# A layer with 32 experts: one gather of four moved under the last experts, an addition moved to the shared expert, and two stage starts rearranged

## The chip, the cores and the metric

One core of a Trainium2 chip runs the whole kernel. The metric is the device time of one execution in microseconds (us). TensorE (PE in the profile) multiplies; VectorE (DVE), ScalarE (ACT) and GpSimd (POOL) do the elementwise work; SyncE (SP) only issues transfers. POOL issues transfers too, among them the indirect ones, which take a row number for each of 128 partitions from a table.

## The reference

Input x is 2 batches of 1024 tokens with 512 features, so T = 2048 tokens. The layer is attention (16 heads of 32, causal), a layer norm, a mixture of experts with one shared expert, and a second layer norm. Cut to what matters:

```python
x = layernorm(x + attention(x, w_qkv, w_out))
logits = x @ router_w.T                                   # 32 experts
scores = sqrt(softplus(logits))
idx = top_k(scores + expert_bias, 4)
share = scores[idx] / (sum(scores[idx]) + 1e-20)
ffn = clamped_swiglu(x, shared_weights)
for e in 32 experts:
    ffn += share_of[e][:, None] * clamped_swiglu(x, weights[e])
return layernorm(x + ffn)
```

The four chosen experts of a token are added up, so their order among themselves does not matter.

## The kernel before, in words

The program is a row of stages, each a block with an instruction list for every engine; a block ends when all engines have come to its end. Inside a block the lists run freely and wait for each other through semaphores. A product in fp32 is done as three matmuls on values split into a high and a low part (`hi`, `lo`).

- **project** (L114): the query, key and value projections. SP loads the query third of the weights (`w_raw`, 1 MB) and four groups of 512 tokens (`x_raw`, 1 MB each), one transfer for each. ACT makes `w_hi`, DVE `w_lo`; then for the first group ACT makes `x_hi` in four chunks (`c`) and DVE `x_lo`. PE begins when all of `w_lo` and the first chunk of `x_lo` are there.
- **attend**: POOL and DVE set constants (`setup`): `mask`, `ident`, `ident_b`, `vs`, `zeros` and others on POOL; on DVE, when POOL's are done, the running denominators `rd` and a row of ones in each of the 8 buffers of the ring `ks`, then `mx2`. SP meanwhile loads pieces of queries and keys (`qs`, `ks`). PE waits for all of `setup` and then computes the score pieces of 9 groups (`LEAD`), three groups for each of the heads 0 to 2, before the main loop.
- **mix**: output projection, layer norm 1 and router logits. It leaves `x1_all`, the normed tokens, in SBUF.
- **route**: DVE finds each token's top four experts; `idx_f` holds their numbers by falling score, `hot` their one-hot rows, `slots` the row of each (token, choice) in the sorted list. Every expert's rows are padded to whole tiles of 128; there are 96 tiles, the first 16 of them the shared expert's, in token order.
- **experts** (L1075): POOL first scatters the tokens into `xs` by `slots` (64 indirect transfers, L1150). PE meanwhile runs the shared expert on tiles 0 to 15. Then SP, which waits for all the scatters, loads the sorted tiles `xt`, and PE, ACT and DVE run tiles 16 to 95, expert by expert. For each expert ACT makes the high half of its weights and POOL the low half (`low`, L1138), and POOL loads the next weights. ACT copies each result out of PSUM (`take_y`, L1241) into a two-tile buffer `y`, and SP stores it to `ys` in DRAM (L1182). `w_raw` is a ring of three weight buffers of 128x3072. Tiles that no expert uses are filled with zeros by POOL after its scatters (L1159).
- **combine** (L1426): token tiles in pairs, four tile buffers. For each tile SP loads the shared expert's row (`yh`, L1464), POOL gathers the four experts' rows (`yr`, L1475, 64 in all). DVE computes z = x1 + yh (L1515), adds share times row four times (L1521), takes mean and variance (L1525, L1528), ACT scales (L1489), SP stores (L1462). POOL gathers into a buffer again when the tile four before it has had its four additions.

In these inputs the last three experts (numbers 29 to 31) own tiles 91 to 95. A token has four different experts, so the lowest of the four numbers is at most 28.

Of the kernel before, what the change touches and what calls it, by code (L numbers as in the profile page):

```python
# [27 lines left out]
P = 128  # L28
# [3 lines left out]
T = B * S  # L32
# [81 lines left out]
def project(nc, xT, w_qkv, q_hi, q_lo, k_hi, k_lo, v_all):  # L114

    with ExitStack() as ctx:
# [11 lines left out]
        x_in = [m.sem(f"x_in{s}") for s in range(2)]  # L128
# [14 lines left out]
        def _(sp):  # L143
            for n in range(4):
                sp.sem_inc(stored[n], 32)
            for n in range(3):
                sp.dma_start(w_raw[:, :, n * D:(n + 1) * D], w_v[:, :, n * D:(n + 1) * D]).then_inc(w_in[n], 16)
                if n != 1:
                    s = n // 2
                    sp.dma_start(x_raw[:, s], xT_v[:, :, s * G:(s + 1) * G]).then_inc(x_in[s], 16)  # L150
            for s in range(2):
                sp.wait_ge(x_in[s], 16)
                sp.dma_start(x_raw[:, 2 + s], xT_v[:, :, (2 + s) * G:(3 + s) * G]).then_inc(x_in[s], 16)
# [14 lines left out]
        def _(act):  # L168
            act.wait_ge(w_in[0], 16)
            act.activation(w_hi[:, :, 0:D], w_raw[:, :, 0:D], ACT.Copy).then_inc(w_high, 1)  # L170
            with act.Fori(0, B) as b:
                for s in range(2):
                    g = 2 * b + s
                    act.wait_ge(x_in[s], 16 * b + 16)
                    act.wait_ge(made, NO * (g + 1))
                    for c in range(DC):
                        act.activation(x_hi[:, s:s + 1, c], x_raw[:, bass.ds(g, 1), c], ACT.Copy).then_inc(x_high, 1)
# [7 lines left out]
        def _(dve):  # L185
            dve.sem_inc(low, 4)

            dve.wait_ge(w_high, 1)
            dve.tensor_tensor(w_lo[:, :, 0:D], w_raw[:, :, 0:D], f32(w_hi[:, :, 0:D]), ALU.subtract).then_inc(w_low, 1)
# [125 lines left out]
def attend(nc, q_hi, q_lo, k_hi, k_lo, v_all, kept, ident, w_out, router_wT, xs_zero):  # L315
# [3 lines left out]
    with ExitStack() as ctx:  # L319
# [7 lines left out]
        SETUP = 11 + RING + 2 + 2  # L327
# [37 lines left out]
        setup = m_.sem("setup")  # L365
# [70 lines left out]
        def _(pool):  # L436
            pool.memset(zeros[:], 0.0).then_inc(setup, 1)
            pool.memset(ident[:], 0.0).then_inc(setup, 1)
            pool.memset(mask[:], 0.0).then_inc(setup, 1)
            pool.memset(ident_b[:], 0.0).then_inc(setup, 1)  # L440
            pool.memset(f32(kept.r_hi[:]), 0.0).then_inc(setup, 1)
            pool.memset(f32(kept.r_lo[:]), 0.0).then_inc(setup, 1)
            for p in range(2):
                pool.memset(vs[p][:, :, :, HD:], 1.0).then_inc(setup, 1)
            pool.wait_ge(setup, 8)
            for one in (ident, ident_b):
                pool.affine_select(out=one[:], in_=one[:], compare_op=ALU.not_equal, fill=1.0, base=0,
                                   pattern=[[-1, P]], channel_multiplier=1).then_inc(setup, 1)
            pool.affine_select(out=mask[:], in_=mask[:], compare_op=ALU.is_ge, fill=NEG, base=0,
                               pattern=[[-1, P]], channel_multiplier=1).then_inc(setup, 1)  # L450
# [100 lines left out]
        def _(dve):  # L551
            dve.wait_ge(setup, 11)
            for g in range(2):
                dve.memset(kept.rd[g][:], 1.0).then_inc(setup, 1)
            for r in range(RING):
                dve.memset(f32(ks[r][3 * HD:3 * HD + 1, :]), 1.0).then_inc(setup, 1)
            for p in range(2):
                dve.memset(mx2[p][:], NEG).then_inc(setup, 1)  # L558
            dve.wait_ge(setup, SETUP)
# [17 lines left out]
        def _(pe):  # L577
# [269 lines left out]
def route(nc, x1_all, logits, bias, xs_shared, slots, score, hot, starts, tile_q, weights, bufs):  # L847
# [5 lines left out]
    with ExitStack() as ctx:  # L853
# [5 lines left out]
        idx_f = m.sb("idx_f", [P, NT, TOPK])  # L859
        iota_i = m.sb("iota_i", [P, E], I32)  # L860
# [80 lines left out]
        def _(dve):  # L941
# [62 lines left out]
            dve.wait_ge(did, steps())  # L1004
# [70 lines left out]
def experts(nc, weights, bufs, x1_all, slots, xs, ys, ident, starts, tile_q, tile_expert, ends):  # L1075


    with ExitStack() as ctx:
# [47 lines left out]
        def half(n, size):  # L1126

            return bass.ds((n % 2) * size, size)
# [469 lines left out]
```

## Time and profile before

| | us |
|---|---|
| median of 3 runs | 1256.8 (1254.87 to 1259.94) |
| the profiled execution | 1257.82 |
| its span in the profile | 1256.2 |
| PE busy | 1030.3 (82% of the span) |
| POOL busy / DVE busy / ACT busy | 527.3 / 635.1 / 500.0 |

The profiled execution's own time is 1.6 us longer than its span, and 1.0 us above the median. A busy share is an average over stages with different limits: what an edit in one stage does is to be read from that stage's rows.

### The profile page before, as it was taken

The page shows a single profiled execution, that of the slowest core. Times are in us where ns is not written, and L with a number is a line of the kernel's source. Part 1 is how long each engine was busy: PE and PEld are TensorE (multiplying, and loading weights), DVE is VectorE, ACT ScalarE, POOL GpSimd, SP SyncE. Part 2 cuts the span into 40 slices and gives each one's busy share as a digit, 9 for nine tenths or more (in the row PEclk, how much of TensorE's full clock was granted, in tenths as well). Part 3 has the DMA queues.
Part 4 walks back from the last instruction along what each step waited for, and adds up shares of the span by engine and source line. Part 5 has one row for each costly group of instructions (what it writes and reads, how often), then busy time and mean ns, then how long its engine had stood idle before and what let it go on. Part 6 is the DMA issues. An engine that isn't in the chain of part 4 may idle for free. (4 is left out here: it accounts for less than half of the span.)

```text
span 1256.2 us, 19743 instructions
## 1 busy us (share of the span) xinstructions
PE 1030.3 (82%) x5066; PEld 748.5 (60%) x5067; DVE 635.1 (51%) x1263; ACT 500.0 (40%) x934; POOL 527.3 (42%) x451
## 2 busy tenths in 40 slices
PE   6999769999999999989348959999999999996000
PEld 5777635554545555478236848787778878884000
DVE  3333285666656666157674424444443444444587
ACT  2111104554454444622322424655465565542111
POOL 4000103224423332323027784557575674432774
PEclk9999958999999999989658979999999999998555
DMA  8332481566666655450549877676676676433796
GB/s 317 118 114 111 143 203 60 160 165 171 175 169 163 175 163 145 121 177 1 185 186 351 316 273 256 232 266 244 221 254 217 249 264 248 159 109 119 237 299 214
DMA packets 105765, 243.36 MB, mean 194 GB/s; under 512 B 23792, under 2 KB 24048, under 8 KB 101488
## 3 DMA queue, kind: packets, MB, share of 16 engines
q1 hardware_dynamic: 89856, 157.29, 39.7%
q0 software_dynamic: 15856, 85.47, 19.4%
q8 instruction: 21, 0.34, 0.1%
q14 instruction: 32, 0.26, 0.1%
HBM read 140.59 MB, written 97.65 MB: 190 GB/s over the span
## 5 line engine op out<-in xcount | busy, mean ns | idle before, releaser
L1138 POOL TENSOR_TENSOR expert_w_lo<-w_raw,expert_w_hi 128x3072 fp32r<-128x3072 f32 x31 | 211.3, 6817 | 151.7 <-ACT expert_w_hi L1218 151.7
L566 DVE TENSOR_REDUCE mx<-ps_s 128x1 f32<-128x512 f32 (+3 forms) x384 | 197.0, 551 | 115.2 <-PE ps_s L589 87.8
L523 ACT ACTIVATE probs<-ps_st 128x512 f32<-128x512 f32 (+1 forms) x320 | 156.7, 552 | 176.9 <-PE ps_st L609 176.7
L105 PE MATMUL ps_gu<-expert_w_hi,xT_hi 128*128 (+1 forms) x384 | 152.5, 397 | 10.0 <-DVE xT_lo L1290 6.4
L464 POOL TENSOR_SCALAR_AFFINE_SELECT probs<-probs 128x256 f32<-128x256 f32 x128 | 51.2, 408 | 257.5 <-ACT probs L523 255.8
L589 PE MATMUL ps_s<-ks,qs 96*128 96x512 f32 (+3 forms) x384 | 142.8, 396 | 16.3 <-DVE mx L558 15.1
L1296 DVE TENSOR_SCALAR gu<-ps_gu 128x512 f32<-128x512 f32 x96 | 66.3, 691 | 173.0 <-PE ps_gu L105 173.0
L105 PE MATMUL ps_gu<-expert_w_hi,xT_lo 128*128 (+1 forms) x384 | 151.4, 394 | 0.0
L105 PE MATMUL ps_gu<-expert_w_lo,xT_hi 128*128 (+1 forms) x384 | 151.3, 394 | 0.0
L630 PE MATMUL ps_o<-probs,vs 128*64 128x512 f32 (+3 forms) x768 | 147.0, 504 | 0.0
L609 PE MATMUL ps_st<-qs,ks 97*128 97x512 f32 (+3 forms) x384 | 136.9, 394 | 1.3 <-ACT probs L523 1.3
L1229 ACT ACTIVATE ps_gu<-gu (+1 forms) x96 | 37.2, 387 | 204.3 <-DVE gu L1296 204.3
L589 PEld LDWEIGHTS ps_s<-ks,qs 96*128 96x128 f32 x384 | 78.8, 206 | 31.2 <-DVE mx L558 15.5
L1218 ACT ACTIVATE expert_w_hi<-w_raw 128x3072 fp32r<-128x3072 f32 x31 | 85.8, 2766 | 22.6 <-PE ps_e L105 22.6
L1300 DVE TENSOR_TENSOR h<-ps_gu,gu 128x256 f32<-128x256 f32 x96 | 40.8, 425 | 104.7 <-ACT ps_gu L1229 104.7
L609 PEld LDWEIGHTS ps_st<-qs,ks 97*128 97x128 f32 x384 | 70.8, 196 | 36.1 <-issue 29.1
L1150 POOL DMA_INDIRECT xs<-x_all,slots x64 | 67.4, 1053 | 55.6 <-issue 55.6
L105 PEld LDWEIGHTS ps_gu<-expert_w_hi,xT_hi 128*128 128x128 f32 x384 | 73.4, 191 | 28.0 <-issue 10.9
L105 PE MATMUL ps_e<-expert_w_hi,hT_hi 128*128 x192 | 84.3, 439 | 5.0 <-DVE hT_lo L1306 4.8
L1475 POOL DMA_INDIRECT yr<-ys,slots x64 | 67.2, 1050 | 42.7 <-PEq L1428 23.5
L105 PEld LDWEIGHTS ps_gu<-expert_w_hi,xT_lo 128*128 128x128 f32 x384 | 73.2, 191 | 15.6
L105 PEld LDWEIGHTS ps_gu<-expert_w_lo,xT_hi 128*128 128x128 f32 x384 | 73.4, 191 | 15.1
(189 smaller groups left out, 1835.4 us busy)
## 6 DMA issues: line engine op xcount, KB each, us to landing
w_raw<-in_weights_dram POOLq DMA_DIRECT2D x30, 1536.0 KB, 7.0
xs<-zeros SPq DMA_DIRECT2D x32, 784.0 KB
xt<-xs SPq DMA_DIRECT2D x98, 256.0 KB, 3.5
ys<-y SPq DMA_DIRECT2D x96, 256.0 KB
qs<-q_hi SPq DMA_DIRECT2D x64, 128.0 KB, 3.2
ks<-k_hi SPq DMA_DIRECT2D x64, 128.0 KB, 3.4
w_raw<-in_weights_dram SPq DMA_DIRECT2D x3, 1536.0 KB, 17.4
ys<-zeros_e POOLq DMA_DIRECT2D x9, 512.0 KB, 8.5
```

The costliest lines, as they stand in the source:

```text
L105: mm = pe.matmul(out, l, r, start=(first and n == 0), stop=(last and n == len(pairs) - 1))
L464: pool.affine_select(out=at, in_=at, compare_op=ALU.is_ge, fill=0.0, base=0, pattern=[[0, 2], [1, P]], channel_multiplier=-1).then_inc(mas ...
L523: act.activation(probs[x][k % 3][:, lo:lo + n], ps_st[u % 3][:, 0:n], ACT.Exp).then_inc(exp_done, 1)
L566: dve.tensor_reduce(out, ps_s[n % 3][:, 0:w], AX.X, ALU.max).then_inc(s_taken, 1)
L589: mm = pe.matmul(bank[:, 0:w], qs[i % RING][0:3 * HD, t * P:(t + 1) * P], ks[i % RING][0:3 * HD, k0:k0 + w], start=True, stop=not diag, sk ...
L609: mm = pe.matmul(ps_st[u % 3][:, at:at + w], ks[i % RING][:, kb * P:(kb + 1) * P], qs[i % RING][:, q0:q0 + w], start=True, stop=True)
L630: mm = pe.matmul(ps_o[g][x * W:(x + 1) * W, q0:q0 + w], vs[m % 2][:, kb, x, :], probs[x][k % 3][:, col:col + w], start=(kb == 0), stop=(k ...
L1138: pool.tensor_tensor(w_lo[:, slot[q]], w_raw[q % RAW][:], f32(w_hi[:, slot[q]]), ALU.subtract).then_inc(w_low, 1)
L1150: pool.indirect_dma_start(xs, bass.IndirectOffsetOnAxis(ap=slots[:, t, k:k + 1], axis=0), x1_all[:, t, :], None).then_inc(sent, 16)
L1218: act.activation(w_hi[:, slot[q]], w_raw[q % RAW][:], ACT.Copy).then_inc(w_high, 1)
L1296: dve.tensor_scalar(gu[:, both], ps_gu[:, both], ALPHA, -ALPHA, ALU.min, ALU.max).then_inc(clipped, 1)
L1475: pool.indirect_dma_start(yr[p][:, k, :], None, ys_rows, bass.IndirectOffsetOnAxis(ap=slots[:, t, k:k + 1], axis=0)).then_inc(gathered[p], 16)
```

## The change

Four things are edited.

1. In **project** the query third of the weights and every token group are loaded in four chunks, each with its own semaphore (`w_first`, `x_in[s][c]`). ACT and DVE split the weights chunk by chunk, and PE waits for chunk c of both only before its first products with c.
2. In **attend** POOL makes `mask`, `ident_b` and `ident` first and PE waits for these alone (`marks`) before the 9 leading groups. The rows of ones in `ks` and `rd` move from DVE to POOL, behind the marks; PE waits for `setup` after the leading groups.
3. In **route** four small DVE instructions reorder each token's four experts so that choice 0 is the lowest numbered. In **experts**, POOL issues the 16 gathers of choice 0 (`least`) after its last `low`, into the weight ring `w_raw`, when all tiles below `done` (here 91) are stored. The zero fill now starts at tile pair `done // 2`, so it covers 12 pairs in place of 9, and SP waits for it before it stores the pairs from `early` on. **combine** gathers only choices 1 to 3 (48 gathers), and its first multiply-add reads `least(t)` and `yh`.
4. In **experts** DVE adds `x1_all` while it takes the shared expert's tiles 0 to 13 out of PSUM (`add_x`, 128x512), in place of ACT's copy; **combine** keeps that addition for tiles 14 and 15 only.

```diff
@@ project, sync / scalar / vector / tensor
-            for n in range(3):
-                sp.dma_start(w_raw[:, :, n * D:(n + 1) * D], w_v[:, :, n * D:(n + 1) * D]).then_inc(w_in[n], 16)
...
+            for c in range(DC):
+                sp.dma_start(w_raw[:, c, 0:D], w_v[:, c, 0:D]).then_inc(w_first[c], 16)
+            for c in range(DC):
+                load_x(0, c)
+            for n in range(1, 3):
                 sp.dma_start(w_raw[:, :, n * D:(n + 1) * D], w_v[:, :, n * D:(n + 1) * D]).then_inc(w_in[n], 16)
...
-            act.wait_ge(w_in[0], 16)
-            act.activation(w_hi[:, :, 0:D], w_raw[:, :, 0:D], ACT.Copy).then_inc(w_high, 1)
+            for c in range(DC):
+                act.wait_ge(w_first[c], 16)
+                act.activation(w_hi[:, c, 0:D], w_raw[:, c, 0:D], ACT.Copy).then_inc(w_high, 1)
...
-            pe.wait_ge(w_low, 1)
...
                             if o == 0:
+                                pe.wait_ge(w_low, c + 1)
                                 pe.wait_ge(x_low, DC * g + c + 1)
@@ attend, tensor
-            pe.wait_ge(setup, SETUP)
+            pe.wait_ge(marks, 6)
             for grp in range(LEAD):
...
+            pe.wait_ge(setup, SETUP)
@@ route, vector
+            four = idx_f[:].rearrange("p t (r o) -> p t r o", o=2)
+            for o, op in enumerate((ALU.min, ALU.max)):
+                dve.tensor_tensor(halves[:, :, o, :], four[:, :, :, 0], four[:, :, :, 1], op).then_inc(did, 1)
...
+            for o, op in enumerate((ALU.min, ALU.max)):
+                dve.tensor_tensor(four[:, :, :, o], halves[:, :, :, 0], halves[:, :, :, 1], op).then_inc(did, 1)
@@ experts, gpsimd
-            with pool.Fori(last + 1, TILES_MAX // 2 + 1) as j:
+            with pool.Fori(done // 2, TILES_MAX // 2 + 1) as j:
...
             for q in range(2, NQ):
                 low(q)
...
+            pool.wait_ge(w_low, NQ)
+            for p in range(2):
+                out = value(pool, ((done + (1 - p)) // 2) * 16 + 16)
+                pool.wait_ge(zeroed, 1)
+                pool.wait_ge(y_out[p], out)
+            for t in range(NT):
+                pool.indirect_dma_start(least(t), None, ys,
+                                        bass.IndirectOffsetOnAxis(ap=slots[:, t, 0:1], axis=0)).then_inc(least_in, 16)
@@ experts, vector
+            def add_x(n, p):
+                dve.wait_ge(y_done, n + 3)
+                dve.wait_ge(y_free, n + 3)
+                at = slice(p * D, (p + 1) * D)
+                dve.tensor_tensor(y[:, at], ps_y[:, at], x1_all[:, n, :] if isinstance(n, int) else x1_all[:, bass.ds(n, 1), :],
+                                  ALU.add).then_inc(y_taken, 1)
@@ combine, gpsimd / vector
-                for k in range(TOPK):
-                    pool.indirect_dma_start(yr[p][:, k, :], None, ys_rows,
+                for k in range(1, TOPK):
+                    pool.indirect_dma_start(yr[p][:, k - 1, :], None, ys_rows,
...
+            dve.wait_ge(least_in, 16 * NT)
...
-                    dve.tensor_tensor(z[p][:], x1_all[:, t, :], yh[p][:], ALU.add).then_inc(step[u], 1)
+                    if t >= ADDED:
+                        dve.tensor_tensor(yh[p][:], x1_all[:, t, :], yh[p][:], ALU.add).then_inc(share, 1)
```

How the instructions move on three engines. First SP at the start of project, where `w_raw` are weights and `x_raw` tokens; before:

```order
L147 DMA w_raw<-in_w_qkv_dram 128x4x512
L150 DMA x_raw<-in_xT_dram 128x4x512
L147 DMA w_raw<-in_w_qkv_dram 128x4x512 x2
L150 DMA x_raw<-in_xT_dram 128x4x512
L153 DMA x_raw<-in_xT_dram 128x4x512 x2
```

and of the change:

```order
L152 DMA w_raw<-in_w_qkv_dram 128x512 x4
L148 DMA x_raw<-in_xT_dram 128x512 x4
L156 DMA w_raw<-in_w_qkv_dram 128x4x512 x2
L148 DMA x_raw<-in_xT_dram 128x512 x12
L163 UNCONDITIONAL_BRANCH
```

The first weights and the first tokens keep their place at the head, in eight transfers of 256 KB in place of two of 1 MB; the key and value weights follow.

Second, POOL at the start of attend; before, with DVE waiting for the last of these before it sets `rd` and `ks`:

```order
L437 MEMSET zeros 128x512
L438 MEMSET ident 128x128
L439 MEMSET mask 128x128
L440 MEMSET ident_b 128x128
L441 MEMSET rw_hi 128x512
L442 MEMSET rw_lo 128x512
L444 MEMSET vs 128x16x32 x2
L447 ISA
L447 AFFINE_SELECT ident<-ident 128x128
L447 AFFINE_SELECT ident_b<-ident_b 128x128
L449 AFFINE_SELECT mask<-mask 128x128
```

and of the change:

```order
L450 MEMSET mask 128x128
L450 MEMSET ident_b 128x128
L450 MEMSET ident 128x128
L452 ISA
L452 AFFINE_SELECT mask<-mask 128x128
L455 AFFINE_SELECT ident_b<-ident_b 128x128
L455 AFFINE_SELECT ident<-ident 128x128
L459 MEMSET ks 1x1024 x8
L462 MEMSET vs 128x16x32 x2
L463 MEMSET zeros 128x512
L464 MEMSET rw_hi 128x512
L465 MEMSET rw_lo 128x512
```

The six instructions that PE waits for now stand first; the eight `ks` rows have come over from DVE and stand behind them, and two memsets of `rd` follow the last row shown.

Third, POOL at the end of experts and in combine; before:

```order
L1133 DMA w_raw<-in_weights_dram 128x3072
L1138 TENSOR_TENSOR expert_w_lo<-w_raw,expert_w_hi 128x3072 x3
L94 REGISTER_ALU
L1078 UNCONDITIONAL_BRANCH
L1468 UNCONDITIONAL_BRANCH
L1475 DMA yr<-ys,slots 128x512 x64
```

and of the change, where the two rows L94 are the waits for the stored tiles:

```order
L1171 TENSOR_TENSOR expert_w_lo<-w_raw,expert_w_hi 128x3072 x3
L94 ISA x2
L1202 DMA w_raw<-ys,slots 128x512 x16
L1106 UNCONDITIONAL_BRANCH
L1539 UNCONDITIONAL_BRANCH
L1546 DMA yr<-ys,slots 128x512 x48
```

Sixteen of the 64 gathers have moved from combine to the end of experts' POOL list.

## Rows read from the trace of the kernel before

**Rows 1.** Windows: busy us of each engine (instructions), clock, DMA share, GB/s.

```profile
4.00:6.00 2.00, 0.00 (x0) 0.00 (x0) 0.00 (x0) 0.00 (x0) 0.00 (x0) 1.00 1.04 397
...
1152.00:1256.20 104.20, 0.00 (x0) 0.00 (x0) 73.80 (x151) 17.46 (x34) 67.17 (x64) 0.51 0.77 246
...
1206.00:1211.00 5.00, 0.00 (x0) 0.00 (x0) 4.75 (x13) 2.00 (x4) 3.78 (x5) 0.50 1.00 373
```

**Rows 2.** Timeline, project: start, duration, engine, line, [idle before <-releaser].

```profile
6.40 1.91 ACT L170 ACTIVATE w_hi<-w_raw 128x2048 fp32r<-128x2048 f32 x1 [4.17 <-DMA w_raw<-in_w_qkv_dram]
8.34 2.29 DVE L189 TENSOR_TENSOR w_lo<-w_raw,w_hi 128x2048 fp32r<-128x2048 f32 x1 [8.34 <-ACT w_hi L170]
...
11.29 0.79 PE L105 MATMUL acc_qkv<-x_hi,w_hi 128*128 128x512 f32 x1 [11.29 <-DVE x_lo L195]
...
17.00 0.63 PE L105 MATMUL acc_qkv<-x_lo,w_hi 128*128 128x512 f32 x1
...
17.93 0.39 PE L105 MATMUL acc_qkv<-x_lo,w_hi 128*128 128x512 f32 x1
```

**Rows 3.** Timeline, start of attend.

```profile
153.43 1.01 POOL L444 MEMSET vs<- 128x512 f32 x2
...
155.16 0.30 POOL L449 TENSOR_SCALAR_AFFINE_SELECT mask<-mask 128x128 bf16<-128x128 bf16 x1
...
164.44 0.91 DVE L556 MEMSET ks<- 1x1024 f32 x1 [0.16 <-issue]
...
165.56 0.90 PE L589 MATMUL ps_s<-ks,qs 96*128 96x512 f32 x2 [15.07 <-DVE mx L558]
...
173.42 0.38 PE L597 MATMUL ps_s<-ident,mx 128*8 128x128 f32 x1 [0.98 <-DVE mx L572]
```

**Rows 4.** Landing of the ks loads that SP issued at 153.87 and at 159.43.

```profile
DMA to landing us min/median/max: 3.2/3.2/3.2
...
DMA to landing us min/median/max: 4.8/4.8/4.8
```

**Rows 5.** Timeline, route and the first routed tiles of experts.

```profile
638.35 0.19 DVE L1033 TENSOR_TENSOR scan<-scan 128x31 f32<-128x31 f32 x1
...
737.92 7.48 POOL L1159 DMA_DIRECT2D ys<-zeros_e  x9 [0.88 <-POOL zeros_e L1153]
...
742.36 1.11 PE L1361 MATMUL ps_x<-ident,xt 128*128 128x128 f32 x4 [14.85 <-DMA xt<-xs]
...
772.24 2.76 ACT L1218 ACTIVATE expert_w_hi<-w_raw 128x3072 fp32r<-128x3072 f32 x1
```

**Rows 6.** Timeline, end of experts.

```profile
1125.42 6.81 POOL L1138 TENSOR_TENSOR expert_w_lo<-w_raw,expert_w_hi 128x3072 fp32r<-128x3072 f32 x1 [12.21 <-ACT expert_w_hi L1218]
...
1132.38 0.34 SPq L1182 DMA_DIRECT2D ys<-y  x1
...
1138.59 14.12 SPq L1182 DMA_DIRECT2D ys<-y  x5
```

**Rows 7.** Timeline, combine.

```profile
1155.01 2.29 DVE L1495 TENSOR_TENSOR picked<-hot,score 128x2048 f32<-128x2048 f32 x1
1155.68 2.52 POOL L1475 DMA_INDIRECT yr<-ys,slots  x1 [23.46 <-PEq L1428]
...
1187.33 1.29 DVE L1515 TENSOR_TENSOR z<-x_all,yh 128x512 f32<-128x512 f32 x2
...
1215.64 1.02 POOL L1475 DMA_INDIRECT yr<-ys,slots  x1 [0.31 <-issue]
...
1241.12 0.95 POOL L1475 DMA_INDIRECT yr<-ys,slots  x1 [0.30 <-issue]
...
1245.33 4.73 DVE L1521 SCALAR_TENSOR_TENSOR z<-yr,shares,z 128x512 f32<-128x512 f32 x7 [1.88 <-DMA yr<-ys,slots]
```

**Rows 8.** Landing of the gathers yr issued from 1176 to 1240.

```profile
DMA to landing us min/median/max: 3.5/4.6/6.5
```

**Rows 9.** Landing of the shared rows yh issued from 1176 to 1240.

```profile
DMA to landing us min/median/max: 4.1/5.5/7.2
```

More of the change, by code:

```diff
@@ L186, in _ @@
             dve.sem_inc(low, 4)
-            dve.wait_ge(w_high, 1)
-            dve.tensor_tensor(w_lo[:, :, 0:D], w_raw[:, :, 0:D], f32(w_hi[:, :, 0:D]), ALU.subtract).then_inc(w_low, 1)
+            for c in range(DC):
+                dve.wait_ge(w_high, c + 1)
+                dve.tensor_tensor(w_lo[:, c, 0:D], w_raw[:, c, 0:D], f32(w_hi[:, c, 0:D]), ALU.subtract).then_inc(w_low, 1)
             with dve.Fori(0, B) as b:
@@ L551, in _ @@
         def _(dve):
[L552 to L556, printed above, removed]
             for p in range(2):
-                dve.memset(mx2[p][:], NEG).then_inc(setup, 1)
-            dve.wait_ge(setup, SETUP)
+                dve.memset(mx2[p][:], NEG).then_inc(mx2_made, 1)
+            dve.wait_ge(mx2_made, 2)
             for i in range(NH):
@@ L1065, with __init__ @@
 class ExpertBuffers:
-    def __init__(self, m):
-        self.w_raw = [m.sb(f"w_raw{r}", [P, WCOLS]) for r in range(RAW)]
+    def __init__(self, m, w_raw):
+        self.w_raw = w_raw
         self.w_hi = m.sb("expert_w_hi", [P, WB * WCOLS], F32R)
@@ L1072, in __init__, with experts @@
         self.xt = m.sb("xt", [P, 2 * D])
-def experts(nc, weights, bufs, x1_all, slots, xs, ys, ident, starts, tile_q, tile_expert, ends):
+def experts(nc, weights, bufs, x1_all, slots, xs, ys, ident, starts, tile_q, tile_expert, ends, least, least_in):
     with ExitStack() as ctx:
@@ L1192, in _ @@
                 load(n + 2, n % 2)
-            with sp.Fori(2, NT // 2 - 1) as j:
-                pair(j)
+            with sp.Fori(0, NT // 2 - 3) as i:
+                pair(i)
             sp.wait_ge(x_in[0], 16)
@@ L1241, in take_y, with tiles @@
                 act.activation(y[:, half(n, D)], ps_y[:, half(n, D)], ACT.Copy).then_inc(y_taken, 1)
-            def tiles(first, end):
+            def tiles(first, end, take=True):
                 with act.Fori(first, end) as n:
@@ L1344, in _ @@
                     h_part(2 * j + (1 - p), 1 - p)
+                    if added[1 - p]:
+                        add_x(2 * j - p, p)
+            pair(0, (False, True))
+            with dve.Fori(1, ADDED // 2) as j:
+                pair(j, (True, True))
+            pair(ADDED // 2, (True, False))
+            with dve.Fori(ADDED // 2 + 1, last) as j:
+                pair(j, (False, False))
             gated_product(2 * last + 1, 1)
@@ L1423, in _, with combine @@
                 down(2 * last + t, t, q[t])
-def combine(nc, x1_all, ys_shared, ys_rows, slots, score, hot, out):
+def combine(nc, x1_all, ys_shared, ys_rows, slots, score, hot, least, least_in, out):
     with ExitStack() as ctx:
@@ L1561, in build @@
             mix(nc, kept, x, ident, x1_all, logits)
+        w_raw = [m.sb(f"w_raw{r}", [P, WCOLS]) for r in range(RAW)]
+        least_in = m.sem("least_in")
+        least = lambda t: w_raw[t // (WCOLS // D)][:, t % (WCOLS // D) * D:(t % (WCOLS // D) + 1) * D]
         with ExitStack() as inner:
-            bufs = ExpertBuffers(Mem(nc, inner))
+            bufs = ExpertBuffers(Mem(nc, inner), w_raw)
             route(nc, x1_all, logits, bias, xs[0:T, :], slots, score, hot, starts, tile_q, weights, bufs)
-            experts(nc, weights, bufs, x1_all, slots, xs, ys, ident, starts, tile_q, tile_expert, ends)
-        combine(nc, x1_all, ys[0:T, :], ys, slots, score, hot, out)
+            experts(nc, weights, bufs, x1_all, slots, xs, ys, ident, starts, tile_q, tile_expert, ends, least, least_in)
+        combine(nc, x1_all, ys[0:T, :], ys, slots, score, hot, least, least_in, out)
 def lay_out(gate, up, down):
```

132 lines of the change are left out of this document (81 added, 51 removed).

## The prediction

> **What bounds the kernel now.** The page's busy shares come first, and they mislead: PE is busy for 82% of the span, but none of the four edits touches PE's work. They touch stretches in which PE stands still, so each is read from the windows and timelines of its own stretch.
>
> In project PE's first matmul comes at 11.29, released by DVE's x_lo; before that lie the landing of the whole weight third at 6.40, ACT's 1.91 for w_hi, and DVE's w_lo from 8.34 for 2.29 [rows 2]. The reader is to see a chain of whole-array steps, although the transfers before it run at 397 GB/s [rows 1].
>
> At the start of attend PE is idle for 15.07 until 165.56, released by the last of DVE's constants (mx). The masks that its first products need end at 155.16 + 0.30 = 155.46; what follows is mainly DVE's eight ks rows at 0.91 + 0.16 each, of which the last starts at 164.44 [rows 3].
>
> In route and at the first routed tile, PE waits 14.85 until 742.36 for a load of sorted tokens, which waits for the scatters [rows 5].
>
> In combine PE does nothing; DVE is busy for 73.80 and POOL for 67.17 of 104.20 us [rows 1]. POOL's column hides its issue gaps of 0.30 behind each gather. Its 64 gathers run from 1155.68 to 1241.12 + 0.95 = 1242.07; without the first (2.52) that is 83.87/63 = 1.33 each, and DVE's multiply-adds wait for a gather at the end [rows 7]. So POOL's issue rate bounds combine, and DVE is not far behind.
>
> **Project.** At 397 GB/s [rows 1] a chunk of 262 KB takes 0.66 us. The last weight chunk lands at 6.40 as now, the first three 0.66 apart before it, from 4.4. A quarter of ACT's and DVE's whole-array instructions is about 0.5 and 0.6 [rows 2], so w_lo is finished at about 6.4 + 0.5 + 0.6 + a hand-over of 0.2 = 7.7. The first x chunk lands 0.66 after the last weight chunk, at 7.1, and takes ACT and DVE 0.6 + 0.7 more: PE starts at about 8.45, against 11.29, a gain of **2.8**. The remaining x chunks come 0.66 apart, while PE needs 12 matmuls of 0.43 start to start for each output, 3 for a chunk, so PE is not starved. If small transfers land later by one chunk, 2.0 is left; if x_hi overlaps better, 3.5.
>
> **Attend.** POOL needs six short instructions before the marks are done; its longer list before needed until 155.46 [rows 3], so about 153.4 after the change. What is late next is the loads: the 9 leading groups need the first three heads' qs and ks. The ks load of 159.43 needs 4.8 to land [rows 4], at 164.2, and it belongs to the third head. One head's work takes about (173.42 - 165.56) = 7.9 us with its turn [rows 3]; starting at about 157.2, when the first head's last piece has landed (issued at 153.87, 3.2 to land [rows 4]), heads 1 and 2 are wanted at 165.1 and 173.0, after they land. PE starts 165.56 - 157.2 = **8.3** earlier. The moved memsets must then be done before 157.2 + 3 x 7.9 = 180.9. POOL's price for a 1x1024 memset isn't in the trace; nearest are its vs memsets, 0.5 each for 128x512 [rows 3], and DVE's own 0.91. By the first bound the setup ends near 162, by the second near 166, and at 2 us each near 174: all before 180.9, so the move costs nothing, and it would cost only beyond 2.8 us each. Range of the term: 4.5 (the loads reach the group 4 us late) to 8.5.
>
> **Route.** Four DVE instructions on 128x32 values, nearest row the scan's 0.19 plus a hand-over of 0.03 [rows 5]: 0.9 at most, 0.5 if the pairs overlap. They precede the slots and so the scatters, and so the 742.36: a loss of **0.7**, in full.
>
> **Shared tiles.** add_x moves 14 additions from ACT to DVE (the nearest row is combine's own, 1.29 for two [rows 7]), inside the stretch where PE ends idle for 14.85 [rows 5]. That idle time is the cover: DVE would have to be late by 14.85 in all before it moves 742.36, and 14 x 0.65 = 9.0 is less even if none overlaps. Cost 0.
>
> **Zero fill.** Nine issues take 7.48 [rows 5], so three more take 2.5. Behind them on POOL stands low(2), which was to start at 745.4, and low(2) is needed only by expert 1, whose weights follow four tiles of expert 0; ACT starts the next weight split at 772.24 [rows 5]. The delay is covered by over 15 us. The 1.5 MB written beside the first loads cost about 0.3 (0 to 1): **0.3** lost.
>
> **Gathers under the last experts.** The last low ends at 1125.42 + 6.81 = 1132.23; the last tile that the gathers need is stored from 1132.38 on, so they start at about 1134.6, with an estimated 2.2 for the store (the quickest gather needs 3.5 [rows 8]). Sixteen at 0.95 to 1.02 + 0.30 take 20.3: about 1155. The last stores of the others end at 1138.59 + 14.12 = 1152.7, and combine began at 1155.01 [rows 6, 7]. So the block ends 0.3 to 0.8 later, 0.6 taken, and nearly all of 16 gathers is hidden.
>
> **Combine.** POOL: start 1156.3, 2.52 for the first and 47 x 1.33 = 62.5: the last is issued at 1220.4 and lands 4.2 later, as before (1241.12 to 1245.33 [rows 7]). Behind the last landing stood 1256.2 - 1245.33 = 10.87 with seven multiply-adds; one choice fewer leaves five, 1.35 less. End by POOL's rate: 1234.1. DVE: 73.80 busy [rows 1] minus 14 additions of 0.645 (1.29 a pair, [rows 7]) is 64.8, which with waits for ACT ends no later. DMA: a pair of tiles moves 6 gathers, 2 yh and 2 stores of 262 KB, 2.62 MB; at 373 GB/s with a share of 1.00 [rows 1] that is 7.0 us, against POOL's 6 x 1.33 = 8.0. All three lie within 1 us a pair, so they will meet: yr lands after 3.5 to 6.5 and yh after up to 7.2 [rows 8, 9]. I add 0.3 for each of seven pairs: end 1236.3, a gain of **19.9** with the late start in it. Bounds: 24.5 if gathers fall to 1.25 without the additions beside them, 17 with 0.7 a pair.
>
> **Sum.** 1257.82 - 2.8 - 8.3 + 0.7 + 0.3 - 19.9 = 1227.8 for the profiled execution, which is 1.0 above the median: **1227**. Its own range by the bounds is 1219 to 1234.
>
> **A rule that speaks against it.** The first gather of combine took 2.52 while DVE's tensor-tensor from two SBUF arrays ran for 2.29; beside a multiply-add a gather took 1.02, against 0.95 alone [rows 7]. The Trainium skill, page "SBUF — State Buffer", section "Who interferes with whom", says that a VectorE instruction with two SBUF inputs contends with a GpSimd instruction that reads SBUF, through a port pair that one holds exclusively. By that rule the multiply-adds too, which read rows and z from SBUF, would hold up gathers; the trace shows 0.07 for them, and 1.57 more for the first gather, so it agrees in part only.
>
> **Rivals.**
> - *DVE's instructions hold up the gathers*: with additions gone, DVE is in multiply-adds most of the time, and each of the 48 gathers waits on average half of one (0.34) in place of 0.07; 48 x 0.27 = 13 longer: 1240. For it: the 2.52; against it: 1.02 beside a multiply-add [rows 7]. Chance 0.07.
> - *Combine becomes bound by transfers*: the pair pitch becomes 9.0 in place of 8.3, with yh landing after 7.2 [rows 9], stretched by the denser traffic: 7 or so us later, 1234. For it: share 1.00 in a window of combine [rows 1]. Against: most such windows were under it. Chance 0.14.
> - *Loads hold attend*: gain 4.5, in place of 8.3, as the second head's pieces land late: 1231. Chance 0.06.
> - *The change doesn't hide the gathers*: the wait for stored tiles ends late, at the end of the last stores, and all sixteen run after it: 16 x 1.27 = 20 given back, 1247. Against: tile 90 is stored at 1132.38, six tiles ahead of the end [rows 6]. Chance 0.04.
> - *Slower than before: TensorE's clock*. In project's first 6 us a matmul is shown with 0.63, afterwards with 0.39 [rows 2], 0.24 apart; I read the two as its lower and higher level (1.2 and 2.4 GHz). If PE, starting on chunks with gaps and in attend on late loads, stays at the lower level for another 125 matmuls, 30 us are lost and the change decides to nothing; beyond 155 it is slower by more than 0.5%. Against: PE has its work without gaps once the first chunks are there. It would give 1263. Chance 0.02.
>
> **Chances.** The forecast itself 0.67; the range 1219 to 1238 leaves out the last two rivals, most of the first and tails, 0.15 together. 0.5% of the time (6.3 us) is about what a measurement can tell from no change. Faster by more than that takes all cases but the clock: 0.96; within it 0.02; slower 0.02.
>
> **What the profile after would show.** PE's first matmul near 8.5; PE's first score piece near 157 with a load, not a memset, as its releaser; the eight ks memsets on POOL at 1 us each; PE idle until about 732 in place of 742.36 (moved by 2.8 + 8.3 - 0.7); sixteen gathers w_raw<-ys before the block of combine; gathers in combine still 1.25 to 1.33 start to start, and combine 81 long (from DVE's first instruction to the span's end) in place of 101. Wrong would make it: gathers of 1.5 or more, DVE waits for yh, PE held at the setup wait behind POOL's ks rows, or the sixteen gathers standing after the last store.

## The result, and the profile after

The change takes 1240.32 us (median of 4 runs, 1237.07 to 1245.53) against 1256.76 for the kernel before: ratio 0.987, 95% interval 0.9849 to 0.989. It is faster, as forecast, and clear of noise, though by less than 2%: by 16.4 us and not by 30. The time lies 2.3 above the upper end of the range.

The profiled execution took 1240.29, its span is 1238.6. The timeline of the change at the places that the prediction named:

```profile
10.20 0.79 PE L105 MATMUL acc_qkv<-x_hi,w_hi 128*128 128x512 f32 x1 [10.20 <-DVE x_lo L206]
...
156.29 0.87 PE L603 MATMUL ps_s<-ks,qs 96*128 96x512 f32 x2 [6.90 <-DMA ks<-k_hi]
...
718.83 0.39 PE L105 MATMUL ps_gu<-expert_w_hi,xT_lo 128*128 x1
...
735.87 1.11 PE L1431 MATMUL ps_x<-ident,xt 128*128 128x128 f32 x4 [16.66 <-DMA xt<-xs]
...
760.03 0.66 PE L1431 MATMUL ps_x<-ident,xt 128*128 128x128 f32 x4 [1.80 <-DMA xt<-xs]
...
766.36 0.66 PE L1431 MATMUL ps_x<-ident,xt 128*128 128x128 f32 x4 [1.36 <-DMA xt<-xs]
...
1148.73 0.39 PE L105 MATMUL ps_e<-expert_w_hi,hT_lo 128*128 x1
...
1151.84 0.95 POOL L1202 DMA_INDIRECT w_raw<-ys,slots  x1 [0.30 <-issue]
...
1158.37 2.29 DVE L1566 TENSOR_TENSOR picked<-hot,score 128x2048 f32<-128x2048 f32 x1 [12.16 <-PEq L1106]
...
1158.96 2.52 POOL L1546 DMA_INDIRECT yr<-ys,slots  x1 [6.17 <-PEq L1498]
...
1223.58 1.02 POOL L1546 DMA_INDIRECT yr<-ys,slots  x1 [0.30 <-issue]
```

and the two rows of the kernel before that answer to 718.83 (the last matmul of the shared tiles) and to 1148.73 (the last of all), and that were not shown yet:

```profile
727.12 0.39 PE L105 MATMUL ps_gu<-expert_w_hi,xT_lo 128*128 x1
...
1151.17 0.39 PE L105 MATMUL ps_e<-expert_w_hi,hT_lo 128*128 x1
```

Set side by side with [rows 2], [rows 3], [rows 5] and [rows 7], each place shows how far the program has come ahead. The last column adds up the terms of the prediction.

| place | before | after | moved | forecast |
|---|---|---|---|---|
| PE's first matmul | 11.29 | 10.20 | -1.1 | -2.8 |
| first score piece of attend | 165.56 | 156.29 | -9.3 | -11.1 |
| last shared-tile matmul | 727.12 | 718.83 | -8.3 | -10.4 |
| first sorted tile | 742.36 | 735.87 | -6.5 | -10.4 |
| last matmul of the experts | 1151.17 | 1148.73 | -2.4 | -10.1 |
| DVE's first work in combine | 1155.01 | 1158.37 | +3.4 | -9.5 |
| end of the span | 1256.2 | 1238.6 | -17.6 | -30.0 |

The reader is to see where the column of moves turns round. Up to the shared tiles it falls short of the forecast by some 2. Between the last shared tile and the last expert it gives back 5.9, at the end of the experts another 5.8, and combine then gains 21.0 (101.2 long before, 80.2 after), 0.5 more than was forecast for it.

The first loss shows in TensorE's waits: 16.66 before the first sorted tile in place of 14.85, and new waits of 1.80 and 1.36 at 760 and 766, all for loads of sorted tiles (xt). How long these loads took from issue to landing, nine of them between 736 and 776 before, and eight between 728 and 770 after:

```profile
DMA to landing us min/median/max: 2.6/5.1/8.9
```

```profile
DMA to landing us min/median/max: 2.7/8.2/12.2
```

The median goes from 5.1 to 8.2 and the longest from 8.9 to 12.2. The median alone says little: in the kernel below that undoes the early gathers TensorE waits only 0.30 more for loads behind the first one, and its loads between 728 and 770 landed so:

```profile
DMA to landing us min/median/max: 2.5/7.2/8.7
```

The second loss stands in the timeline above: POOL's last early gather ends at 1151.84 + 0.95 = 1152.79, and nothing in combine begins before 1158.3. Before, combine began 3.8 after the last matmul (1151.17 to 1155.01), when the last stores had landed; now it begins 9.6 after it.

Combine, by the groups of its lines (busy us, mean ns | idle before, and what ended it), and by window as in [rows 1]:

```profile
L1546 POOL DMA_INDIRECT yr<-ys,slots x48 | 51.3, 1069 | 20.5 <-issue 14.0 <-PEq L1498 6.2 <-DVE z L1597 0.3
L1597 DVE SCALAR_TENSOR_TENSOR z<-yr,shares,z 128x512 f32<-128x512 f32 x48 | 32.7, 745 | 5.3 <-DMA yr<-ys,slots 5.3
...
L1597 DVE SCALAR_TENSOR_TENSOR z<-w_raw,shares,yh 128x512 f32<-128x512 f32 x16 | 11.3, 748 | 2.0 <-DMA yh<-ys 2.0
```

```profile
1158.30:1238.60 80.30, 0.00 (x0) 0.00 (x0) 65.43 (x137) 17.27 (x33) 51.33 (x48) 0.50 0.79 261
```

A gather takes 1.07 of POOL's time in place of 1.05, and DVE waits only 5.3 for gathers and 2.0 for yh: it is busy for 65.43 of 80.3, as the prediction worked out from its 73.80 less nine.

### The profile page after: what moved, and what is told of

Read it like the earlier page. It is cut to its first block and busy times, and to the rows that moved or that the text cites. A ratio compares the mean times of both kernels' runs of the same rounds, so it can differ in the third digit from the quotient of the medians.

```text
span 1238.6 us, 19777 instructions
## 1 busy us (share of the span) xinstructions
PE 1030.8 (83%) x5066; PEld 746.7 (60%) x5067; DVE 627.5 (51%) x1262; ACT 494.0 (40%) x923; POOL 536.8 (43%) x464
## 3 DMA queue, kind: packets, MB, share of 16 engines
q0 software_dynamic: 16288, 87.04, 19.8%
## 5 line engine op out<-in xcount | busy, mean ns | idle before, releaser
L105 PEld LDWEIGHTS ps_gu<-expert_w_hi,xT_hi 128*128 128x128 f32 x384 | 73.2, 191 | 29.1 <-issue 12.2
L1431 PE MATMUL ps_x<-ident,xt 128*128 128x128 f32 x392 | 60.0, 277 | 27.8 <-DMA xt<-xs 19.8
```

Source lines behind the costliest of these rows:

```text
L105: mm = pe.matmul(out, l, r, start=(first and n == 0), stop=(last and n == len(pairs) - 1))
L1431: tr = pe.transpose(ps_x[:, at], xt[:, at], ident[:])
```

## Experiments

Each kernel is the change with one edit, unless said otherwise. Times are medians of 4 runs and more, the reference beside them the change's own 1240.3. The four runs of the change lie 8.5 apart, and the kernel before, timed again beside the experiments, had medians from 1256.0 to 1257.7. So where two medians differ by 2 or less, the trace has to decide, and a trace is one execution.

**Which transfers delay the sorted tiles?** First, all twelve zero fills are issued three weight splits later, behind low(4), near 772:

```diff
-            with pool.Fori(done // 2, TILES_MAX // 2 + 1) as j:
...
-            for q in range(2, NQ):
+            for q in range(2, 5):
+                low(q)
+            with pool.Fori(done // 2, TILES_MAX // 2 + 1) as j:
...
+            for q in range(5, NQ):
                 low(q)
```

> The change with its twelve zero fills issued behind the fifth weight split on POOL (low(4)) in place of ahead of low(2). Theory (the fills fill the transfer engines just when the first sorted tiles are loaded): landings of the sorted tiles xt in the first 30 us fall from 7 to 12 us to about 4, TensorE's waits for them at 760 and 766 (1.8 and 1.4 us) go, and combine begins 4 to 6 us earlier; about 1235 against 1240. Rival (the weight loads or the scatters make the loads late, not the fills): waits and time as in the change, 1240.

Measured: 1236.5 (1235.1 to 1238.0), 3.8 less than the change, near the theory's 1235. TensorE's only long wait there is the first, 14.62, and the landings are back (between 728 and 770):

```profile
DMA to landing us min/median/max: 2.5/2.6/6.5
```

From the first sorted tile to the last matmul it takes 410.4, against 412.9 in the change and 408.8 before. Then only the three added fills are moved, nine stay where they were:

```diff
+            with pool.Fori(last + 1, TILES_MAX // 2 + 1) as j:
...
+            with pool.Fori(done // 2, last + 1) as j:
```

> The change with nine zero fills ahead of low(2), as in the kernel before, and only the three added ones behind low(4). Theory (the three added fills alone overfill the transfer engines while the first sorted tiles are loaded): the waits of TensorE at the third and fourth sorted tile vanish or fall under 0.5, the stretch from the first sorted tile to TensorE's last matmul shrinks from 412.9 to about 410.3; about 1236. Rival (all twelve are at fault alike, or the weight loads): waits of 1 to 3 us stay, 1239 to 1240.

Measured: 1238.4 (1234.9 to 1241.8). The run's time is between the two theories, its trace, taken of the fastest of the four runs, is not: the stretch is 409.6, and the wait for the first tile

```profile
732.24 1.12 PE L1437 MATMUL ps_x<-ident,xt 128*128 128x128 f32 x4 [14.57 <-DMA xt<-xs]
```

with none for a load at the next tiles. Over all profiled kernels the two groups do not overlap: with twelve fills at the old place (the change and the seven experiments below that keep them there) TensorE stands for 16.4 to 17.3 from the start of its last shared matmul to the first sorted tile, and needs 411.4 to 413.3 from there to its last matmul; with nine or none there, 14.9 to 15.5 and 408.8 to 410.6. So three fills more, 1.5 MB, cost about 4 us.

How they do it is argued and not shown. The argument is that the loads that TensorE waits for stand in a queue that was full already. Two things speak for care. The nine fills ahead of the three cost nothing that the runs show: from the last shared matmul to TensorE's last it is 424.6 with the nine in their old place and 425.4 with none there. And the three fills do more than move bytes: they start POOL's next weight split (`low`) 2.5 later, and the two weight loads of 1.5 MB that follow are issued 8.1 apart (746.68 and 754.80) in place of 9.3 with the three moved (742.43 and 751.75). No run tells the fills' bytes from the closer weight loads.

**Why does combine start so late?** POOL waits for the landing of its gathers before it leaves the stage:

```diff
+            pool.wait_ge(least_in, 16 * NT)
```

> The change with one more wait: POOL waits for the landing of its sixteen early gathers before it leaves the stage of the experts. Theory (the end of the stage waits until POOL's gathers have landed, so the 5.5 us from POOL's last issue to the barrier are mostly landing): combine begins at 1158.3 within 0.5, no change of the time. Rival (the 5.5 us are what POOL needs after its last instruction in any case, such as fetching the next code): combine begins about 3 to 4 us later, 1243 to 1244.

Measured: 1241.9 (1240.1 to 1243.0). POOL's last gather and DVE's first work in combine:

```profile
1149.75 0.95 POOL L1202 DMA_INDIRECT w_raw<-ys,slots  x1 [0.30 <-issue]
```

```profile
1159.48 2.29 DVE L1567 TENSOR_TENSOR picked<-hot,score 128x2048 f32<-128x2048 f32 x1
```

From the gather's end it is 8.8, 3.2 more than in the change: the theory falls, and its rival stands. (The time itself moved by 1.6 only.) The stage's end does not wait for the landing; a wait that lasts until the landing comes on top. What fills the interval stands in the view of the stage's line (1106): POOL's list of the stage ends with an instruction named DRAIN, shown with its duration in ns and its start in us. First that of this run, then that of the change:

```profile
L1106 POOLq DRAIN  x1: 4643/4643/4643, 1154.5 to 1154.5; - x1
```

```profile
L1106 POOLq DRAIN  x1: 17832/17832/17832, 1140.2 to 1140.2; - x1
```

Here it starts when the gathers have landed, and ends at 1159.2. In the change it starts while POOL still has gathers to do, and ends at 1158.0, 5.3 after the last of them; combine begins 0.3 behind it in both. Next, six memsets behind the gathers:

```diff
...
+            for n in range(6):
+                pool.wait_ge(zeroed, n + 1)
+                pool.memset(zeros[:, 0, :], 0.0).then_inc(zeroed, 1)
...
```

(and before the gathers a wait for the landing of the fills, which read what the memsets overwrite)

> The change with six more memsets of 128x512 on POOL (some 3.2 us with the wait for each) after its sixteen early gathers. Theory (POOL needs about 5.5 us after its last instruction, of whatever kind, before the end of the stage is released): the interval from the last gather's end to combine grows from 5.5 to about 8.7, 1243. Rival (the 5.5 us run from the last gather and are the aftermath of the gathers): the memsets are hidden, the interval stays 5.5 to 6, 1240.

Measured: 1242.0 (1239.8 to 1245.3).

```profile
1148.72 0.94 POOL L1204 DMA_INDIRECT w_raw<-ys,slots  x1 [0.30 <-issue]
1149.66 3.46 POOL L1208 MEMSET zeros_e<- 128x512 f32 x6
1158.88 2.53 POOL L1552 DMA_INDIRECT yr<-ys,slots  x1 [5.76 <-PEq L1504]
```

DVE begins combine at 1158.29, 8.6 after the last gather and 5.2 after the last memset: the interval runs from POOL's last instruction, as the theory had it. Of the 5.2 the DRAIN takes 4.64:

```profile
L1106 POOLq DRAIN  x1: 4643/4643/4643, 1153.3 to 1153.3; - x1
```

To see whether the gathers in the list matter at all, a kernel without them (the early gathers undone as in the experiment on parts below) has POOL held by 40 memsets:

```diff
+            pool.wait_ge(rest_out, 144)
+            pool.wait_ge(w_low, NQ)
+            for n in range(40):
+                pool.wait_ge(zeroed, n + 1)
+                pool.memset(zeros[:, 0, :], 0.0).then_inc(zeroed, 1)
...
```

> The kernel with the early gathers undone (64 gathers in combine, nine fills), and POOL kept busy behind its last weight split by 40 memsets of 128x512 (about 23 us, until about 1149), so that it is the last engine to finish the stage, with no gather in it. Theory (POOL needs 5 to 6 us after its last instruction, whatever that was): combine begins 5 to 6 us after the last memset, near 1155, and the time is about 6 above that of the kernel without the memsets, 1256 to 1257. Rival (only indirect transfers in POOL's list of the stage make its end slow): combine begins within 2 us of the last memset, 1250 to 1253.

Measured: 1258.9 (1257.6 to 1261.3), 8.2 above the kernel without the memsets.

```profile
1123.75 23.24 POOL L1200 MEMSET zeros_e<- 128x512 f32 x40
```

```profile
1156.00 2.29 DVE L1564 TENSOR_TENSOR picked<-hot,score 128x2048 f32<-128x2048 f32 x1
```

From the last memset's end at 1146.99 to combine it is 9.0, with no transfer under way: more than the theory said, and far from its rival's 2. The DRAIN takes 8.48 of it:

```profile
L1106 POOLq DRAIN  x1: 8484/8484/8484, 1147.2 to 1147.2; - x1
```

Even so the rival's reason is not refuted: the list of this stage still holds the 64 scatters, which are indirect transfers too. And not all POOL work ends so late. In the kernel before, the same rows of experts, combine and route, with POOL's last work in route ahead of the third, are

```profile
L1078 POOLq DRAIN  x1: 15044/15044/15044, 1125.7 to 1125.7; - x1
```

```profile
L1428 POOLq DRAIN  x1: 19320/19320/19320, 1228.6 to 1228.6; - x1
```

```profile
611.47 0.40 POOL L911 TENSOR_SCALAR_AFFINE_SELECT before<-ones_r 128x128 bf16<-128x128 bf16 x1
```

```profile
L853 POOLq DRAIN  x1: 496/496/496, 611.4 to 611.4; - x1
```

In experts the DRAIN ends at 1140.7, 8.5 after POOL's last weight split [rows 6], and in combine near 1248, 5.9 after the last gather [rows 7]. In route it ends 0.1 after POOL's last work, and so it does in project, attend and mix. In these four stages POOL issues no transfer, in experts and combine it does; no run takes all transfers out of POOL's list of experts, so that this is the reason is not shown. What the DRAIN waits for stays open: it is not the landing, and in this run no DMA queue, those that carry instructions included, moves a packet while it lasts.

Four early gathers fewer make POOL finish sooner:

```diff
-            for t in range(NT):
+            for t in range(12):
                 pool.indirect_dma_start(least(t), None, ys,
...
+                for k in range(0 if t >= 12 else 1, TOPK):
```

> The change with twelve of the sixteen least-expert gathers under the last experts and four (token tiles 12 to 15) back in combine. Theory (the four last early gathers hold back the end of the stage): POOL's last early issue at 1147, combine begins when the last stores have landed, about 1152.5 to 1153 in place of 1158.3. Combine itself is longer by 5.2 if POOL's issue rate alone bounds it, and by about 1 to 2 if VectorE and transfers bound it as much; total 1235 to 1240, most likely 1237. Rival (the stage ends late for another reason): combine begins at 1158 and the time is 1241 to 1245.

Measured: 1240.0 (1238.2 to 1242.2). DVE begins combine 4.8 after the last matmul (1147.52 to 1152.29) in place of 9.6, and combine is 83.9 long in place of 80.2: 4.8 won and 3.7 given back, so each gather moved back costs 0.93 in this pair of traces, of the 1.33 that POOL's rate alone would cost.

**Project.** The key and value weights are held back until the second token chunk has landed:

```diff
+            sp.wait_ge(x_in[0][1], 16)
             for n in range(1, 3):
                 sp.dma_start(w_raw[:, :, n * D:(n + 1) * D], w_v[:, :, n * D:(n + 1) * D]).then_inc(w_in[n], 16)
```

> The change with SP waiting for the second token chunk before it issues the key and value weights. Theory (the key and value weights share the transfer engines with the first token chunks): the first token chunk lands near 7.3 in place of 8.6, TensorE begins near 9.0 in place of 10.2, the time is about 1 us shorter, 1239. Rival (the small transfers themselves are slow): TensorE begins at 10.2 or later, and the key weights come later too; 1240 to 1242.

Measured: 1239.3 (1238.3 to 1242.6); the first matmul comes at 10.27, so these weights are not what delays the chunks. Then weights and tokens alternate:

```diff
             for c in range(DC):
                 sp.dma_start(w_raw[:, c, 0:D], w_v[:, c, 0:D]).then_inc(w_first[c], 16)
-            for c in range(DC):
                 load_x(0, c)
```

> The change with weight and token chunks loaded in turn (weight chunk 0, token chunk 0, and so on) and ACT and VectorE splitting them in that order. Theory (TensorE needs only chunk 0 of both to begin): its first matmul comes near 7 in place of 10.2 to 11.3, the first output is done 2 to 3 us earlier, 1237 to 1238. Rival (the small transfers move too slowly in any order, 200 to 240 GB/s in the change from 5 to 8 us): the first matmul comes early, but the later chunks starve it, and the gain is under 1; 1239 to 1240.

Measured: 1235.3 (1234.9 to 1239.2).

```profile
7.32 0.80 PE L105 MATMUL acc_qkv<-x_hi,w_hi 128*128 128x512 f32 x1 [7.32 <-DVE x_lo L205]
...
9.73 0.79 PE L105 MATMUL acc_qkv<-x_hi,w_hi 128*128 128x512 f32 x1 [0.77 <-DVE x_lo L205]
```

TensorE begins at 7.32 and then waits once for a later chunk; its first output is taken at 14.19, against 15.81 in the change and 16.90 before. The run is 5.0 faster, but only some 2 of it lie in this stage: the first score piece comes at 154.27, against 156.29. The rest lies in stretches that the edit does not touch, and which differ as much between other kernels.

**The parts by themselves.** The set-up of attend as before:

```diff
-            pe.wait_ge(marks, 6)
+            pe.wait_ge(setup, SETUP)
```

(and POOL's and DVE's constants in the old order)

> The change with its second part undone: constants set in the order of the kernel before, and TensorE waiting for all of them. Theory (the stall is worth what the trace shows, 8.2, and nothing later gives it back): TensorE's first score piece near 164.5, 1248 to 1249. Rival (a part of the gain is given back in attention, where its engines run at near capacity anyway): 1243 to 1246.

Measured: 1248.6 (1247.95 to 1249.03), the first score piece at 164.63 behind DVE's constants again: 8.3 slower by the medians and 7.2 by the ratios to the kernel before (0.9927 against 0.987): most or all of the term, and little or nothing later gives it back.

x1 added in combine again for all tiles:

```diff
-        ADDED = NT - 2
+        ADDED = 0
...
```

(in experts and in combine, with ACT's copy of all shared tiles back)

> The change with its fourth part undone: ACT takes all shared tiles, and VectorE adds x1 in combine for all 16 tiles. Theory (with 48 gathers VectorE is as much the bound of combine as POOL): combine grows from 80.3 by nearly all of 14 x 0.645 = 9, to 87 to 90; 1247 to 1250. Rival (POOL's issue rate alone bounds combine): 80 to 82; 1240 to 1242.

Measured: 1243.5 (1240.9 to 1244.2). Its window of combine:

```profile
1158.10:1242.50 84.40, 0.00 (x0) 0.00 (x0) 73.26 (x151) 17.27 (x33) 52.05 (x48) 0.50 0.75 249
```

84.4 in place of 80.3, with DVE busy for 73.26: between the two theories. DVE is busy for 7.8 more, and its idle time falls from 14.9 to 11.1: about half of the additions was on the path and half went into DVE's waits. The time, 3.2 above the change by the medians, is hardly clear of noise (ratios 0.988 and 0.987).

The early gathers undone (64 gathers in combine, nine fills; the reordering stays):

```diff
-                for k in range(1, TOPK):
-                    pool.indirect_dma_start(yr[p][:, k - 1, :], None, ys_rows,
+                for k in range(TOPK):
+                    pool.indirect_dma_start(yr[p][:, k, :], None, ys_rows,
...
```

(and the loop of the sixteen early gathers is gone)

> The change with the early gathers undone: 64 gathers in combine, nine zero fills as before, x1 still added in the shared tiles and the four reordering instructions kept. Theory: the first sorted tiles land as before, and the stage of the experts ends with the last stores, so combine begins 10 to 12 us earlier than in the change, near 1147; POOL's 64 gathers at 1.31 to 1.33 keep combine at 98 to 100; 1246 to 1249. So the early gathers are worth about 7 in all, not 20. Rival (the late start of combine and of the sorted tiles has other reasons): combine begins near 1158 and the time is 1257 or more.

Measured: 1250.7 (1248.2 to 1251.8), above the theory's 1249 and well under its rival's 1257.

```profile
1149.00:1249.10 100.10, 0.00 (x0) 0.00 (x0) 65.84 (x137) 17.26 (x33) 65.41 (x64) 0.50 0.77 252
```

Combine begins 3.9 after the last matmul, as before the change, and is 100.1 long. So the additions alone save 1.1 of 101.2 there, no more than combine differs between kernels with the same combine (80.2 to 81.9), as POOL's 64 gathers bound it, and the early gathers save 19.8 more; less the late start and the fills they are worth 10.4 by the medians and 8.9 by the ratios.

**Both mends together**, the fills behind low(4) and the interleaved loads, with sixteen early gathers:

> The change with the fills behind low(4) and the interleaved loads of project, all sixteen early gathers kept. Theory (both gains add up): 2 to 3 from the loads and 4 to 5 from the fills, 1232 to 1234. Rival (the end of POOL's list hides a part of them): 1235 or more.

and with twelve:

> As the run before, with twelve early gathers and four in combine. Theory (POOL's last instruction and the 5.5 us behind it set the start of combine, and four gathers fewer bring it 5 earlier while combine grows by 3.7): 1 to 1.5 faster than with sixteen, 1231 to 1233. Rival (combine grows by as much as the start comes earlier): no difference.

Measured: 1233.2 (1232.6 to 1234.5) and 1234.5 (1232.4 to 1235.4); ratios to the kernel before 0.9804 (0.9786 to 0.9822) and 0.9811 (0.9792 to 0.9831). Together the mends bring 7.1 (alone 3.8 and 5.0), as the theory had it, and the kernel with sixteen beats both the change and the kernel before. Twelve are no better: combine begins 4.0 earlier by the spans (1151.18 and 1147.15) and is 4.7 longer (80.9 and 85.65), as the rival had it.

## Why the prediction was right in direction and wrong in size

The span shrank by 17.6 in place of 30.0. Of the 12.4 between them, 2.1 are missing by the last shared tile (mostly in project), 5.6 between there and the last expert (about 4 by the zero fills), and 5.2 at the end of the experts (POOL's DRAIN); combine gave 0.5 more. No rival of the prediction came true: what failed are terms of its sum that had no rival.

- **Project (forecast 2.8, measured 1.1).** The step that failed is that a chunk of 262 KB takes 0.66 us at the 397 GB/s of the large transfers. The windows of the change show less:

```profile
3.00:4.00 1.00, 0.00 (x0) 0.00 (x0) 0.00 (x0) 0.00 (x0) 0.00 (x0) 1.00 1.03 391
...
5.00:6.00 1.00, 0.00 (x0) 0.00 (x0) 1.00 (x2) 0.31 (x1) 0.00 (x0) 1.00 0.97 240
6.00:7.00 1.00, 0.00 (x0) 0.00 (x0) 0.03 (x1) 0.24 (x1) 0.00 (x0) 1.00 0.95 201
7.00:8.00 1.00, 0.00 (x0) 0.00 (x0) 0.58 (x1) 0.94 (x2) 0.00 (x0) 1.00 0.95 242
```

From 5 us on the engines are occupied (0.95 to 0.97) but move 201 to 242 GB/s. The size of the loads alone is not the reason: the first weight chunks, of the same size, moved 391 GB/s from 3 to 4 us. In the ten profiled kernels with this part unchanged the first matmul comes between 10.20 and 11.94, with a median of 10.8; against the one trace of the kernel before (11.29) the gain is then 0.5, and no run undoes this part by itself. It wasn't the key and value weights; what slowed the transfers wasn't settled. That the order of the chunks mattered more than the split is shown by the interleaved loads. The clock rival did not come: project's matmuls fall from 0.63 to 0.39 at 16.6 in place of 17.9, and the mean granted clock is 0.919 in place of 0.909. (Its price was read too high: before and after that fall matmuls follow each other 0.43 and 0.23 apart, a difference of 0.20 and not 0.24. And the profile's clock column gives 1.00 for that whole stretch, so it does not show 0.63 to be the lower level there; from 742 to 747 of the kernel before matmuls of 0.63 stand beside a granted clock of 0.50.)
- **Attend (8.3, measured 8.2 in the trace and 7.2 to 8.3 by the run without it).** Right, with the releaser that was named: a load of ks. POOL's eight ks memsets took 7.19 together. The sign "near 157" for the first score piece leaves out the gain of project; by the sum it was 154.5, and it came at 156.29.
- **Route (0.7, measured 0.7).** The stretch from the cast of idx to hot is 0.89 long in place of 0.23.
- **Shared tiles (0).** Nothing on the path: the shared tiles take as long as before.
- **Zero fill (0.3, measured about 4).** This step failed. Its cover was rightly named for POOL's own list: no wait of TensorE names low(2). But the 1.5 MB went into the transfer engines just when they were full and TensorE waited for the loads, as the change's windows show (the last two columns are the share and GB/s):

```profile
747.00:752.00 5.00, 5.00 (x27) 4.16 (x26) 2.14 (x4) 2.30 (x5) 4.55 (x2) 1.00 1.03 402
757.00:762.00 5.00, 3.20 (x18) 2.45 (x17) 1.60 (x3) 1.26 (x3) 0.00 (x0) 1.00 1.04 424
```

That they would be full could be read from the kernel before, with its nine fills:

```profile
747.00:752.00 5.00, 5.00 (x23) 3.73 (x22) 1.12 (x2) 1.12 (x4) 5.00 (x1) 0.90 1.03 395
```

The term of 0.3 (0 to 1) was put without a row for its size. Three fills of 512 KB at 402 GB/s are 3.9 us of the engines' whole time, about what was lost; that the two agree does not show how the loss comes about (see the experiment on the three fills). Of the 5.9 given back in this stretch about 4 are the fills'; the rest is of the size by which executions of one group differ (1.9), and wasn't followed up.
- **Gathers under the last experts (0.6 late, measured 5.8).** This step failed too. Set against the last expert, the gathers ran when and as fast as forecast (1132.97 to 1152.79, 1.25 each). The prediction also had them end last, at about 1155, but let the stage end with them, 0.3 to 0.8 late. In its place the stage waits for POOL's DRAIN, which ends 5.3 after the last gather in the change. In the trace of before POOL's DRAIN ends at 1140.7, hidden behind the last experts; but its row, and that of combine, were there to be read.
- **Combine (20.5 by itself, measured 21.0).** Right, by its parts too: POOL's gathers run from 1158.96 to the issue of the last at 1223.58, 64.6 where 64.1 was worked out; from there to the end it is 15.0, where 13.7 and 2.1 for the meeting of the three bounds were. The rivals in which DVE holds up the gathers, or transfers bound the stage, did not come: gathers took 1.07 on average, and the share is 0.79 over the stage. The first gather took 2.52 again, beside DVE's tensor-tensor from two SBUF arrays at 1158.37; two scatters of the change took 3.93 and 4.05 beside such instructions of 3.36 and 3.35 (at 639.16 and 650.74), where the others took about 0.96. The rule of the Trainium skill ("SBUF — State Buffer", "Who interferes with whom"), by which such an instruction contends with GpSimd's reads, agrees with these rows, and hardly with the gathers beside multiply-adds (1.02, 0.07 more than alone).

## What to carry to other kernels

Work that is moved into "idle" transfer time has to be priced by what else is in the queue at that moment: where the engines were full and TensorE waited for each load, 1.5 MB cost about its full transfer time, and 36 us later it cost nothing that the runs show. When work goes to the end of an engine's list, ask whether that engine becomes the last to finish its stage, and read what its end costs from the row of its DRAIN, which stands in the trace even where it is hidden. And a chunked load helps as far as the first consumer's operands come first: the order of the chunks was worth more than the cutting.

## What the runs showed of the hardware that was not expected

POOL's list of each stage ends with a DRAIN. In the four stages of the kernel before in which POOL issues no transfer it ends 0.1 us after POOL's last work; in experts it ends 8.5 after it, in combine 5.9. When POOL is the last to finish experts, combine begins 5.6 to 6.5 after its last gather, 5.2 after the last of six memsets behind the gathers, and 9.0 after the last of 40 memsets, with no transfer under way; a DRAIN that starts behind all of POOL's work takes 4.64 (behind the wait for the landing, and behind the six memsets) or 8.48 (behind the 40). SP's last store of the kernel before was issued at 1152.4 and combine began 2.6 later, landing included. Loads of 256 KB kept the transfer engines occupied to 0.95 and more and moved 201 to 242 GB/s from 5 to 8 us of the change, against the 397 of 1 MB loads in nearly the same microseconds [rows 1]; but loads of the same size had moved 391 from 3 to 4 us, so it is not their size alone.
